# Four VectorE steps of an eight-core language-model tower rewritten from tensor_scalar to scalar_tensor_tensor

**Trace summary.** One profiled execution on the slowest core, in us unless ns is written; L12 is line 12 of the kernel. 1 busy time (PEld: TensorE's weight loads), 2 busy tenths in 40 slices (PEclk: granted clock), 3 DMA queues, 4 the chain that ended last, 5 costly groups with the idle time before them and its releaser, 6 DMA issues.

```text
span 96.1 us, 2520 instructions; the slowest of 8 cores (94.6 to 96.1 us)
## 1 busy us (share of the span) xinstructions
PE 81.9 (85%) x882; PEld 65.3 (68%) x882; DVE 74.5 (77%) x192; ACT 61.4 (64%) x184; POOL 51.3 (53%) x63
## 2 busy tenths in 40 slices
PE   5965989989697999999999997999699999396760
PEld 5955969857555857778777875987397778265540
DVE  4078549499998299886977579998957998999960
ACT  5017032994785967698989894697879976832410
POOL 0695003939439991966952418724492975433060
PEclk9997599999999999999999999999999999999999
DMA  0793987121201121000100000000011110100113
GB/s 2 136 276 65 224 265 207 22 60 27 62 7 34 44 65 27 18 16 0 55 0 14 21 0 19 8 0 7 0 61 26 63 58 7 55 0 0 55 55 109
DMA packets 5484, 5.21 MB, mean 54 GB/s; under 512 B 1248, under 2 KB 4576, under 8 KB 5472
## 3 DMA queue, kind: packets, MB, share of 16 engines
q1 hardware_dynamic: 5088, 4.01, 16.0%
q0 software_dynamic: 384, 1.05, 4.2%
HBM read 3.48 MB, written 1.05 MB: 47 GB/s over the span
## 4 chain that ended last, share of the span: by engine, by line
PE 40%; DVE 26%; DMA 13%; issue 7%; ACT 6%; SPq 3%; POOLq 1%; POOL 1%; DVEq 0%; ACTq 0%
DMA h<-in_table,ids_sb 6%; DMA gn_sb<-in_gn 5%; DVE xhat L473 5%; PE bank_y L804 4%; PE bank_qk L692 4%; PE bank_s L786 4%; PE bank_g L729 4%; PE bank_v L713 3%; PE bank_o L838 3%; PE bank_qkt L746 3%; DVE rot_sin L487 3%; PE bank_y L808 2%; PE bank_g L770 2%; DVE g_den L516 2%; DVE rot_cos L486 2%
## 5 line engine op out<-in xcount | busy, mean ns | idle before, releaser
L406 POOL TENSOR_TENSOR qk_rot<-rot_cos,rot_sin 128x512 f32<-128x512 f32 x8 | 10.3, 1284 | 15.9 <-DVE rot_sin L487 15.8
L889 PE MATMUL bank_qkt<-zeros 128*128 128x128 f32 x56 | 10.5, 364 | 3.2 <-DMA ident<-in_ident 2.0
L889 PEld LDWEIGHTS bank_qkt<-zeros 128*128 128x128 f32 x56 | 10.0, 276 | 3.4 <-DMA ident<-in_ident 2.2
L934 ACT COPY qbd<-bank_qkt 32x256 f32<-32x256 f32 x32 | 11.5, 360 | 0.5 <-PE bank_qkt L746 0.2
L786 PE MATMUL bank_s<-qbd,kT 128*32 128x512 f32 (+3 forms) x128 | 10.2, 438 | 0.0
L380 POOL DMA_INDIRECT h<-in_table,ids_sb x8 | 8.3, 1040 | 3.5 <-DMA ids_sb<-in_ids 2.3
L398 POOL TENSOR_TENSOR y_lo<-y,y_hi 128x256 fp32r<-128x256 f32 x8 | 6.1, 761 | 7.4 <-ACT y_hi L993 7.4
L473 DVE TENSOR_SCALAR xhat<-h,mv,rstd_sb 128x256 f32<-128x256 f32 x8 | 7.1, 884 | 2.0 <-ACT rstd_sb L973 2.0
L435 POOL TENSOR_TENSOR res<-deq,h 128x256 f32<-128x256 f32 x7 | 5.2, 743 | 5.8 <-DVE deq L590 5.7
L423 POOL TENSOR_TENSOR zT<-yn,gates 128x256 f32<-128x256 f32 x7 | 5.2, 748 | 4.8 <-DVE yn L538 3.9
L486 DVE TENSOR_TENSOR rot_cos<-bank_qk,cos_sb 128x512 f32<-128x512 f32 x8 | 5.4, 674 | 3.1 <-PE bank_qk L698 3.1
(11 more groups left out here) (137 smaller groups left out, 245.4 us busy)
## 6 DMA issues: line engine op xcount, KB each, us to landing
out<-res SPq DMA_DIRECT2D x8, 128.0 KB, 1.9
w_sb<-in_w_qkv SPq DMA_DIRECT2D x3, 256.0 KB
v_turned<-v_sb SPq DMA_DIRECT2D x32, 16.0 KB, 1.8
cos_sb<-in_cos_t SPq DMA_DIRECT2D x1, 256.0 KB, 2.9
sin_sb<-in_sin_t SPq DMA_DIRECT2D x1, 256.0 KB, 5.1
wg_sb<-in_w_g SPq DMA_DIRECT2D x1, 256.0 KB, 5.7
rhs_sb<-in_rhs SPq DMA_DIRECT2D x1, 256.0 KB, 5.3
wo_sb<-in_w_o SPq DMA_DIRECT2D x1, 256.0 KB, 5.2
```

The source lines that it names most:

```text
L406: nc.gpsimd.tensor_tensor(qk_rot[:, t % QK_RING, :], rot_cos[:, t % RING, :], rot_sin[:, t % RING, :], ALU.add).then_inc(rot_added, 1)
L889: pe.matmul(ps_qkt[:, 0, :], zeros[:, :], zeros[:, :], start=True, stop=True)
L934: nc.scalar.copy(qbd[rows, t % QK_RING, :, h, :], ps_qkt[rows, 0:HG, :])
```

**Timings so far.**

| | before |
|---|---|
| time of the slowest core, median of 3 runs | 97.54 us (97.44 to 97.72) |
| span of the profiled execution, slowest core | 96.1 us (cores 94.6 to 96.1) |
| PE busy | 81.9 us, 85% |
| DVE busy (VectorE) | 74.5 us, 77% |
| ACT busy | 61.4 us, 64% |
| POOL busy (GpSimd) | 51.3 us, 53% |
| chain that ended last, share of the span | PE 40%, DVE 26%, DMA 13%, issue 7%, ACT 6% |
| of it, `xhat` (L473) and `g_den` (L516) | 5% and 2% |

**Reference program.**

```python
def _layernorm(x, axis=-1, eps=1e-05):
    m = jnp.mean(x, axis=axis, keepdims=True)
    v = jnp.var(x, axis=axis, keepdims=True)
    return (x - m) / jnp.sqrt(v + eps)
...
def _L0_attn_ref(X, ...):
    ...                                   # Y: rotated q and k, causal decayed scores, times v
    Yn = ((Y - mu) / jnp.sqrt(var + EPS)).reshape(b, s, h * dv) * gn_weight + gn_bias
    gate = X @ W_G
    gate = gate * jax.nn.sigmoid(gate)
    return gate * Yn @ W_O
...
h = embedding(x)                          # (8, 1024, 256)
h = h + _L0_attn_ref(_layernorm(h), ...)
h = h + _L0_ffn_ref(_layernorm(h), L0_ffn_rhs)
```

**Modification.** Four calls of `tensor_scalar` become `scalar_tensor_tensor`. The first scalar stays a per-partition scalar (or the immediate); the second becomes the instruction's second tensor operand, one fp32 column in SBUF that is repeated over the row with a broadcast access pattern. For the gate's 1.0 there is a new column that is filled by a memset at the start. Orders, semaphores and buffers stay.

```diff
@@ normalise1
-                nc.vector.tensor_scalar(xhat[:, t % RING, :], h0[:, t, :], mv1[:, t, 0:1], rstd1_sb[:, t:t + 1],
-                                        ALU.subtract, ALU.mult).then_inc(xhat_done, 1)
+                nc.vector.scalar_tensor_tensor(xhat[:, t % RING, :], h0[:, t, :], mv1[:, t, 0:1],
+                                               rstd1_sb[:, t:t + 1].to_broadcast([P, D]),
+                                               ALU.subtract, ALU.mult).then_inc(xhat_done, 1)
@@ gate_denominator
-                nc.vector.tensor_scalar(g_den[:, u % RING, :], g_exp[:, u % RING, :], EXP_MAX, 1.0, ALU.min, ALU.add)\
+                nc.vector.scalar_tensor_tensor(g_den[:, u % RING, :], g_exp[:, u % RING, :], EXP_MAX,
+                                               one_col[:, :].to_broadcast([P, D]), ALU.min, ALU.add)\
                   .then_inc(g_den_done, 1)
@@ weigh_y
                 for g in range(HG):
-                    ins = nc.vector.tensor_scalar(yn[:, t % RING, g, :], y_scaled[:, t % RING, g, :], gn_sb[:, g:g + 1],
-                                                  gn_sb[:, HG + g:HG + g + 1], ALU.mult, ALU.add)
+                    ins = nc.vector.scalar_tensor_tensor(yn[:, t % RING, g, :], y_scaled[:, t % RING, g, :],
+                                                         gn_sb[:, g:g + 1],
+                                                         gn_sb[:, HG + g:HG + g + 1].to_broadcast([P, P]),
+                                                         ALU.mult, ALU.add)
@@ normalise2
-                nc.vector.tensor_scalar(x2[:, t % RING, :], h2[:, t, :], mv2[:, t, 0:1], rstd2_sb[:, t:t + 1],
-                                        ALU.subtract, ALU.mult).then_inc(x2_done, 1)
+                nc.vector.scalar_tensor_tensor(x2[:, t % RING, :], h2[:, t, :], mv2[:, t, 0:1],
+                                               rstd2_sb[:, t:t + 1].to_broadcast([P, D]),
+                                               ALU.subtract, ALU.mult).then_inc(x2_done, 1)
@@ start of the vector block
+            prepared(nc.vector.memset(one_col[:, :], 1.0))
```

More of the change, by code:

```diff
@@ L192, in build @@
         eps_col = sb("eps_col", [P, 1])
+        one_col = sb("one_col", [P, 1])
         wv_mean = sb("wv_mean", [P, KC, HEADS])
```

**After the run.** The kernel now needs 2.4% more time.

| | before | after |
|---|---|---|
| time of the slowest core, median of 4 runs | 97.55 us (97.44 to 97.72) | 99.75 us (99.08 to 100.17) |
| ratio of the times, 95% interval | | 1.024 (1.019 to 1.029) |
| span of the profiled execution, slowest core | 96.1 us (94.6 to 96.1) | 98.3 us (96.0 to 98.3) |
| DVE busy, slowest core | 74.5 us | 76.9 us |
| POOL busy, slowest core | 51.3 us | 52.4 us |

A forecast was written before the change was run, and what follows sets the result against it. The chain that ended last was put at 40% TensorE and 26% VectorE. 97.54 us, plus 0.6 for longer instructions, minus 1.2 for waits saved, gave about 97.0 us, between 95.6 and 98.3.

The forecast's parts named there:

- tensor_scalar waits for GpSimd: VectorE's xhat and g_den steps: the long ones coincide with GpSimd instructions, xhat 405 to 1621 ns, g_den 294 to 1186 ns.
- 0.07 us longer for each normalisation, 0.12 for g_den: Undisturbed cost of the new form on VectorE, 478 ns against 405 for a normalisation; some 2.3 us of work in all.
- Frees the two long xhat steps from the gather and the memset, 1.1 and 0.5 us, of which three quarters last: Two long xhat steps on the chain, at 18.22 and 34.23 us: 1.6 us saved, of which 1.2 us enters the sum.
- The memset half: The xhat of 34.23 us, which ended as a GpSimd memset did, is freed from it: 0.5 us saved.
- The gather half: The xhat of 18.22 us, which began under a GpSimd gather, is freed from it: 1.1 us saved.
- 0.6 us of the lengthening on the path: Of some 2.3 us of longer VectorE work in all, 0.6 us was put on the chain that ended last.
- The strongest way to the other side: every wait stays, 98.0 us: The gather counts as a reader too, every wait stays, only longer instructions are felt: 98.0 us; chance of slower 0.30.

**Why the prediction was wrong.**

The forecast was 97.0 us, faster by 0.5%, between 95.6 and 98.3. Measured were 99.75 us against 97.55, slower by 2.4% (ratio 1.019 to 1.029). Below, g_den is the gate's denominator, xhat the first layer norm's step, and "the stretch" the time from the start of layer norm 2 of tile 0 to that of tile 5, which is the same on all eight cores within 0.05 us. Core 4 is the core with a granted clock of 1.000 in both profiles.

**The main cause.** `scalar_tensor_tensor` with a repeated column in SBUF still waits for GpSimd instructions that read SBUF, as `tensor_scalar` did, and it is longer by itself; both together put g_den late, and ScalarE's logarithm behind it. With the column of g_den alone moved to PSUM and nothing else changed, no g_den took more than 0.42 us (1.28 us before that), and the stretch fell from 39.65 to 38.38 us; it had been 38.34 in the original. That one column undoes 1.27 of 1.31 us, and it took the kernel from 2.4% above the original to 0.7% above it (97.98 us against 97.22, ratio 1.003 to 1.010). It is a measure of g_den's waits, some of which the original had too, and not of what was added to g_den: with g_den put back to tensor_scalar the stretch was 39.12 us, so 0.53 us are g_den's own. Layer norm 2 alone added 0.23 us, and the xhat and group norm steps together 0.12 us. With those three changed together it was 0.78 us, 0.43 more than the two parts, and the lost race told below (0.78 us for one g_den instead of 0.29) is of that size.

**"tensor_scalar waits for GpSimd": right.** Its long instructions ended as GpSimd's did, although it reads only one tensor from SBUF; a `scalar_tensor_tensor` that reads only one from SBUF showed no wait at all.

**"0.07 us longer for each normalisation, 0.12 for g_den": right.** On core 4 the layer norm 2 step took 0.47 to 0.48 us at its shortest usual length against 0.40, and the shortest g_den 0.41 against 0.28; the group norm's halves stayed at 0.34. VectorE's busy time grew by 2.7 us there (73.2 to 75.9) where 2.3 were forecast, and these 2.7 hold changed waits too.

**"Frees the two long xhat steps from the gather and the memset, 1.1 and 0.5 us, of which three quarters last": the step that failed.** The memset half was right as a mechanism. Core 4's timeline before the change, and then after it:

```profile
32.80 0.97 POOL L386 MEMSET qbd<- 128x1024 f32 x1
32.89 1.03 DVE L473 TENSOR_SCALAR xhat<-h,mv,rstd_sb 128x256 f32<-128x256 f32 x1
33.72 1.33 POOL L406 TENSOR_TENSOR qk_rot<-rot_cos,rot_sin 128x512 f32<-128x512 f32 x1
...
34.71 0.49 DVE L516 TENSOR_SCALAR g_den<-g_exp 128x256 f32<-128x256 f32 x1
```

```profile
32.59 0.97 POOL L387 MEMSET qbd<- 128x1024 f32 x1
32.83 0.48 DVE L474 SCALAR_TENSOR_TENSOR xhat<-h,mv,rstd_sb 128x256 f32<-128x256 f32 x1
...
33.51 1.29 POOL L407 TENSOR_TENSOR qk_rot<-rot_cos,rot_sin 128x512 f32<-128x512 f32 x1
...
34.20 0.89 DVE L518 SCALAR_TENSOR_TENSOR g_den<-g_exp,one_col 128x256 f32<-128x256 f32 x1
```

The new form ran through the memset in 0.48 us. This agrees with the Trainium skill ("SBUF — State Buffer", Who interferes with whom), which says that a VectorE instruction with two SBUF inputs contends with a GpSimd instruction that reads SBUF and not with one that only writes it. But nearly nothing was left of it, because the changed g_den behind it took it back: VectorE reached g_den 0.51 us earlier, and g_den, inside a GpSimd addition, took 0.40 us longer. Layer norm 2 of tile 0 began at 44.66 us instead of 44.78, and from this xhat to it 0.04 us were saved on the average of the eight cores. With g_den's column in PSUM the gain stayed: from this xhat to layer norm 2 of tile 0 it was 11.39 to 11.43 us on seven of the eight cores, against 11.82 to 11.87 in the changed kernel, 11.86 to 11.90 in the original, and 11.76 to 11.80 in the original with g_den alone reading its ones from PSUM.

The gather half did not come up in the changed kernel. The 1.62 us xhat belonged to the slowest core; on core 4 the same instruction took 0.78 us, and waited only for the subtraction on GpSimd. After the change it began, on the slowest core, 0.01 us after that subtraction had begun, and took 1.57 us again:

```profile
18.14 1.29 POOL L393 TENSOR_TENSOR wg_lo<-wg_sb,wg_hi 128x512 fp32r<-128x512 f32 x1
...
18.15 1.57 DVE L474 SCALAR_TENSOR_TENSOR xhat<-h,mv,rstd_sb 128x256 f32<-128x256 f32 x1 [1.64 <-ACT rstd_sb L980]
```

It came up on one core of the kernel with g_den's column in PSUM, whose xhat is the changed one (core 1):

```profile
17.44 0.97 POOL L381 DMA_INDIRECT h<-in_table,ids_sb  x1 [0.16 <-issue]
...
18.23 1.79 DVE L474 SCALAR_TENSOR_TENSOR xhat<-h,mv,rstd_sb 128x256 f32<-128x256 f32 x1 [1.44 <-ACT rstd_sb L980]
...
18.43 1.29 POOL L393 TENSOR_TENSOR wg_lo<-wg_sb,wg_hi 128x512 fp32r<-128x512 f32 x1
```

Undisturbed (0.48 us), this xhat would have ended at 18.71 us. It began 0.20 us ahead of the subtraction and ended 0.30 us after it, so the gather seems to have held it until the subtraction began, and the forecast gain would not have come there either. One core is little to go by: on core 7 of the same run a `tensor_tensor` with two inputs in SBUF began 0.33 us into an earlier gather and took its usual 0.69 us.

**"0.6 us of the lengthening on the path": mis-sized, by a factor of 2.6.** That stretch and what follows it grew by 1.57 us in all. The forecast added the lengthening of instructions and left the starting times of their rivals on GpSimd as they were. In the stretch g_den used to start ahead of GpSimd's mask step, as core 4 shows before the change:

```profile
60.84 0.32 DVE L516 TENSOR_SCALAR g_den<-g_exp 128x256 f32<-128x256 f32 x1
60.97 0.69 POOL L412 TENSOR_SCALAR_AFFINE_SELECT sT<-sT 128x512 f32<-128x512 f32 x1
```

and after the change it comes 0.01 us behind, since the group norm step (0.94 us the pair against 0.86 in this place) and the layer norm step ahead of it had grown by 0.15 us together:

```profile
60.93 0.64 POOL L413 TENSOR_SCALAR_AFFINE_SELECT sT<-sT 128x512 f32<-128x512 f32 x1
60.94 0.90 DVE L518 SCALAR_TENSOR_TENSOR g_den<-g_exp,one_col 128x256 f32<-128x256 f32 x1
61.87 0.42 ACT L963 ACTIVATE g_log<-g_den 128x256 f32<-128x256 f32 x1 [0.86 <-DVE g_den L518]
```

It went from 0.32 to 0.90 us, and ScalarE stood idle for 0.86 us behind it. With both g_den and layer norm 2 put back to tensor_scalar, g_den started ahead again, took 0.29 us, and the stretch fell to 38.46 us; with g_den alone put back it still came level with the mask step, took 0.78 us, and the stretch was 39.12 us. So 0.07 us taken from each layer norm 2 step gave 0.66 us of the stretch back.

**The last part**, from the end of that stretch to VectorE's last instruction, is simple where the clock does not fall: VectorE leads it, and the layer norm 2 steps that follow one another there are longer. On the best core it grew by 0.26 us with all four changed, by 0.28 with layer norm 2 alone, and by nothing with g_den alone. The times of the kernels follow these parts only roughly: with g_den and layer norm 2 put back, 0.12 us of the stretch and nothing of the last part were left, but the kernel took 98.26 us against 97.56 (ratio 1.006 to 1.021), and what holds the rest is open.

**"The strongest way to the other side: every wait stays, 98.0 us": nearer to the mechanism, at too small a price.** The waits for readers stayed, but the rival held only the lengthening and no new waits (and by the forecast's own term of 0.6 us it would stand at 98.1).

**What was left out: a fall of TensorE's clock.** The metric is the slowest of eight cores, and that core lost 0.7 us to one at the end (granted clock 0.74 where it had been 1.00). Over all executions, 89 of 208 core spans of the original kernel had a mean granted clock below 0.99, 19 of 32 of the changed kernel, and 26 of 32 with g_den alone changed; but so had 53 of 80 and 48 of 80 in the two kernels with g_den's column in PSUM, the second of which is no slower than the original. So they were more frequent in slower and faster kernels alike, and why is open. They are not the whole loss: on the cores at 0.99 or more the original took 94.5 us on average and the changed kernel 96.7.

One reading of the chain was off, too: four of the xhat steps lie on it, not five. The sum does not use the count.

**What to carry to other kernels.**

Replacing `tensor_scalar` by a form with a broadcast column does not free VectorE from GpSimd as long as the column lies in SBUF. Count the tensors that a `scalar_tensor_tensor` reads from SBUF, the repeated one included, and ask what GpSimd's instruction does: a memset did not hold it, an addition did. The count does not carry over to `tensor_scalar`, which reads one tensor and waited for both. A constant column in a PSUM bank that has space took every wait away from a step here, though the step behind it then met a part of the wait; it is worth trying where the two engines share a schedule. And where two engines contend, look at how far apart their instructions start: a lead of 0.13 us was lost to 0.15 us of longer work, and cost the gate's step 0.46 us even in its old form.

**What the runs showed of the hardware that was not expected.**

- A `scalar_tensor_tensor` with an immediate and a column in PSUM took 0.39 to 0.42 us for 128x256 fp32 values in all eight places of all eight cores, in both kernels that had it; with the column in SBUF the same instruction took 0.41 to 1.29 us in the changed kernel, and up to 1.40 us where g_den alone was changed.
- The delay goes both ways. The mask step on GpSimd took 0.64 us alone and 0.82 us when it began 0.15 us into a g_den that read its column from SBUF; with the column in PSUM it took 0.64 us although it began 0.13 us into the g_den. Core 4 of the kernel with g_den alone changed, its column in SBUF:

```profile
60.61 0.47 DVE L517 SCALAR_TENSOR_TENSOR g_den<-g_exp,one_col 128x256 f32<-128x256 f32 x1
60.76 0.82 POOL L413 TENSOR_SCALAR_AFFINE_SELECT sT<-sT 128x512 f32<-128x512 f32 x1
```

- Such costs do not add up. Layer norm 2 alone gave 0.23 us, the xhat and group norm steps 0.12, and the three together 0.78.
